# Whole-number weights in fp32r, and batch boundaries written in another order, in a two-layer cross-attention kernel

## The chip, the cores and the metric

The kernel runs on one core of a Trainium2 chip. The metric is the device time of one execution in microseconds, the median of the runs. "Spacing" below is the distance from one instruction's start to the next one's start on the same engine.

## The reference, cut to what matters

`x` is (4, 512, 256), the context (4, 1601, 192). Layer 0 is cross attention with 8 heads of width 256, an output product, a residual and a layer norm. Layer 1 is self attention (16 heads of width 16), cross attention to the same context (16 heads of width 16), and a gated feed-forward of width 1024. Each weight of layer 1 goes through a fake quantisation.

```python
def fake_quant_w(w, n_bits=NBITS):          # NBITS = 8
    levels = 2 ** n_bits - 1
    mn = jnp.min(w)
    mx = jnp.max(w)
    delta = (mx - mn) / levels
    zp = jnp.round(-mn / delta)
    wq = jnp.clip(jnp.round(w / delta) + zp, 0, levels)
    wdq = (wq - zp) * delta
    return w + jax.lax.stop_gradient(wdq - w)

def linear(x, w, b=None):
    y = x @ fake_quant_w(w).T
    return y if b is None else y + b

# layer 0
score = jnp.einsum('bhqd,bhkd->bhqk', Q, K) / math.sqrt(D)
attn = jax.nn.softmax(score, axis=-1)
out = ctx @ Wo + img_embed                   # then layer norm, gamma, beta
# layer 1
x = cross_attn(layernorm(x), layernorm(x), q1_w, k1_w, v1_w, o1_w, o1_b) + x
x = cross_attn(layernorm(x), context, q2_w, k2_w, v2_w, o2_w, o2_b) + x
x = geglu_ff(layernorm(x), w1, b1, w2, b2) + x
```

A dequantised weight is thus a whole number (`wq - zp`, from -255 to 255) times one step `delta` for the whole weight.

## The kernel before, in words

Every engine has its own hand-written program, and they meet at semaphores. All work below is on the one core.

**Setup.** TensorE multiplies the weights of layer 0 together (`scr_a`, `wb`). GpSimd quantises the weights of layer 1 in pieces of 1024 columns, six passes a piece (the loop that ends in L650 to L652), while layer 0's batch 0 already runs. The feed-forward weights are then parked in HBM (`parked`), because layer 0 needs the space, and brought back at L513 and L514 (`w_back`).

**Layer 0.** A loop over 4 batches. For a batch: a first `q_project` (L769), 16 chunks of maxima over 402 keys each (two products, L783 and L784; VectorE reduces each, L1333), the rows of maxima (L791), then 8 heads of 13 key tiles. A head's tile has score products (L800 to L804), exps on ScalarE (L1102, L1103), their low part and sum on VectorE (L1360, L1362), value products (L812 to L816), and inside it the chunks of the next head. A head ends with a reciprocal (L1381). These products are fp32r pairs of a high and a low part. At the end of a batch TensorE makes 13 value tiles (L867 to L871) and 8 key tiles (L879 to L883) of layer 1's cross attention, five products each; ScalarE and VectorE split the keys into three bf16 parts in `stk`, SyncE stores them in 12 pieces (L432, `stack_kx`), then TensorE does the output product of the batch (`ut` x `wb`, L888). VectorE begins the next batch at the loop's head by waiting for all 12 stores, with the first split of the queries (L1320 to L1328) behind that wait. SyncE fetches the next batch's context, key rows, projections and x for every batch, the last one too.

**Layer 1.** 32 units: 16 of self attention (4 query heads of one batch, 4 key tiles each), then 16 of cross attention (13 key tiles each), 272 tiles in all. In each tile TensorE does four score products of 512 columns (L1042), between them chunks of maxima of the next unit (L1000, reduced by VectorE at L1539), then the values of the tile before (L1026); ScalarE takes the exps (L1221) with the constant scale `DH1 ** -0.5`. The end of a unit has copies of the maxima's rows on ScalarE (L1198) before the next unit's first score. The rest of the work is put into tiles by a table, `PLACE`: for each batch the turned rows of a norm (`t`, transposes L905, evacuated by ScalarE with the norm's scale and bias, L1139, into fp32 `xt1`), projections from them (`q`, `k`, `x`, and gate `g` and hidden `h` of the feed-forward, all `project`, L917; self values `v`, L926), output products (`o`, L936) and the feed-forward's output (`y`, L948). Gates are evacuated by ScalarE (L1170), hidden ones by VectorE (L1523). `project` multiplies fp32 by fp32: two products of 512 columns, for each of which the trace shows two instructions. Before the units come the self stages of batches 0 and 1 (place `BEFORE`); behind them, in the tail, the hidden projections and output of batch 2 (`LATE`) and all of batch 3's feed-forward. SyncE stores the three bf16 parts of a projection in 12 DMAs (L471) and loads queries and keys of the next units (L484, L494).

The names in the change: `s[...]` are semaphores, `NB` 4 batches, `KT` 13 key tiles, `FC` 8 pieces of 128 of the feed-forward, `bank(n)` a PSUM bank.

## Time and profile before

| what | value |
|---|---|
| median of 3 runs | 3004.63 us (3005.21, 2996.49, 3004.63) |
| profiled execution, its own time | 2998.24 us |
| its span in the trace | 2996.5 us |
| PE busy | 2712.6 us, 91% |
| PEld busy | 1646.2 us, 55% |
| DVE busy | 2084.7 us, 70% |
| ACT busy | 1293.1 us, 43% |
| POOL busy | 359.0 us, 12% |
| chain that ended last | PE 76%, DVE 12%, SPq 3%, DMA 3%, issue 3%, ACT 2% |

PE is TensorE's matrix product, PEld its weight loads, which overlap it, DVE is VectorE, ACT ScalarE, POOL GpSimd, SP SyncE (SPq its issuing of DMAs). Times in the trace are in us from the span's start. The clock that the profile calls granted is TensorE's, as a share of 2.4 GHz. In this execution the value products at the end of layer 0's batches begin at 447.66, 832.58, 1216.29 and 1601.38 us, the self units run from 1747 to about 2077, the cross units to about 2911, the tail to 2996.5.

### The profile page before, as it was taken

The page shows a single profiled execution, that of the slowest core. Times are in us where ns is not written, and L with a number is a line of the kernel's source. Part 1 is how long each engine was busy: PE and PEld are TensorE (multiplying, and loading weights), DVE is VectorE, ACT ScalarE, POOL GpSimd, SP SyncE. Part 2 cuts the span into 40 slices and gives each one's busy share as a digit, 9 for nine tenths or more (in the row PEclk, how much of TensorE's full clock was granted, in tenths as well). Part 3 has the DMA queues.
Part 4 walks back from the last instruction along what each step waited for, and adds up shares of the span by engine and source line. Part 5 has one row for each costly group of instructions (what it writes and reads, how often), then busy time and mean ns, then how long its engine had stood idle before and what let it go on. Part 6 is the DMA issues. An engine that isn't in the chain of part 4 may idle for free.

```text
span 2996.5 us, 36756 instructions
## 1 busy us (share of the span) xinstructions
PE 2712.6 (91%) x12260; PEld 1646.2 (55%) x12260; DVE 2084.7 (70%) x3781; ACT 1293.1 (43%) x2307; POOL 359.0 (12%) x212
## 2 busy tenths in 40 slices
PE   4698998999989999899998378889999899899899
PEld 3576877787778777777777213333323233233225
DVE  3799875888757887578885477667677566566532
ACT  0132342333323333333333146664576656656661
POOL 2798002000020000200002100010100000000000
PEclk7899998999989999899999679998999999999999
DMA  8000303001030010200102333433232113212100
GB/s 257 8 14 7 138 11 113 4 7 40 11 109 8 7 40 11 110 8 7 40 11 98 113 110 102 113 90 76 59 84 70 40 32 73 43 32 70 31 10 20
DMA packets 129530, 167.00 MB, mean 56 GB/s; under 512 B 40006, under 2 KB 103307, under 8 KB 127568
## 3 DMA queue, kind: packets, MB, share of 16 engines
q1 hardware_dynamic: 128880, 164.68, 19.1%
q8 instruction: 81, 1.33, 0.2%
q0 software_dynamic: 512, 0.53, 0.1%
q14 instruction: 57, 0.47, 0.0%
HBM read 108.55 MB, written 60.56 MB: 56 GB/s over the span
## 4 chain that ended last, share of the span: by engine, by line
PE 76%; DVE 12%; SPq 3%; DMA 3%; issue 3%; ACT 2%; DVEq 0%; POOL 0%; ACTq 0%; POOLq 0%
PE ps L1026 8%; PE ps L1000 7%; PE ps L1042 6%; PE ps L917 5%; PE ps L783 3%; PE ps L784 3%; PE ps L812 3%; DVE nmp L1539 3%; PE ps L769 3%; PE ps L813 3%; PE ps L800 3%; PE ps L804 3%; PE ps L814 3%; PE ps L802 3%; PE ps L816 3%; PE ps L815 3%
## 5 line engine op out<-in xcount | busy, mean ns | idle before, releaser
L1221 ACT ACTIVATE pe<-ps 128x512 f32<-128x512 f32 x1088 | 583.4, 601 | 330.2 <-PE ps L1042 327.0
L1539 DVE TENSOR_REDUCE nmp<-ps 128x1 f32<-128x401 f32 x1024 | 510.3, 567 | 265.7 <-PE ps L1000 265.4
L1102 ACT ACTIVATE pt<-ps 128x512 f32<-128x512 f32 x416 | 248.7, 598 | 908.4 <-PE ps L804 846.6
L1000 PE MATMUL ps<-ks,qs 96*128 96x401 bf16 (+1 forms) x1280 | 423.2, 360 | 49.1 <-DVE nm L1539 19.0
L1042 PE MATMUL ps<-qs,ks 104*128 104x512 bf16 x1088 | 410.2, 390 | 47.1 <-ACT pe L1221 36.2
L1360 DVE TENSOR_TENSOR acc<-acc,pt 128x512 f32<-128x512 f32 x384 | 278.6, 726 | 198.2 <-ACT ph L1103 191.0
L1000 PEld LDWEIGHTS ps<-ks,qs 96*128 96x128 bf16 x1280 | 125.5, 98 | 352.0 <-DVE nmp L1539 199.0
L1362 DVE TENSOR_TENSOR pl<-pt,ph 128x512 fp32r<-128x512 f32 x416 | 300.7, 723 | 0.0
L1333 DVE TENSOR_REDUCE nmp<-ps 128x1 f32<-128x402 f32 x512 | 272.1, 568 | 9.6 <-PE ps L784 4.5
L1042 PEld LDWEIGHTS ps<-qs,ks 104*128 104x128 bf16 x1088 | 104.6, 98 | 276.4 <-ACT pe L1221 167.9
L1103 ACT ACTIVATE ph<-ps 128x512 fp32r<-128x512 f32 x416 | 246.7, 593 | 0.0
L783 PE MATMUL ps<-cA_hi,qa_hi 128*128 128x402 f32 x512 | 191.3, 374 | 47.7 <-DVE qbm L1328 47.7
L1026 PE MATMUL ps<-pe,vg 128*32 128x512 f32 x1664 | 229.9, 622 | 0.1
L1539 DVE TENSOR_REDUCE nm<-ps 128x1 f32<-128x512 f32 x256 | 157.4, 682 | 72.2 <-PE ps L1000 71.9
L812 PE MATMUL ps<-ph,keyhl 128*128 128x512 f32 x416 | 181.6, 436 | 8.8 <-DVE pl L1362 8.8
L784 PE MATMUL ps<-cBm,qmm 65*128 65x402 f32 x512 | 188.8, 369 | 0.0
L800 PE MATMUL ps<-qa_hi,cA_hi 128*128 128x512 f32 x416 | 176.8, 425 | 3.2 <-DVE qbm L1349 3.1
L603 POOL TENSOR_SCALAR cBm<-rawB 1x1601 fp32r<-1x1601 int32 x5 | 29.1, 5814 | 1224.8 <-PE ps L883 1211.4
L804 PE MATMUL ps<-qbm,cBm 67*128 67x512 f32 x416 | 165.6, 398 | 0.0
L813 PE MATMUL ps<-pl,keyhl 128*128 128x512 f32 x416 | 165.0, 397 | 0.0
L814 PE MATMUL ps<-ph,keylo 128*128 128x512 f32 x416 | 164.5, 395 | 0.0
L802 PE MATMUL ps<-qa_hi,cA_lo 128*128 128x512 f32 x416 | 164.1, 394 | 0.0
(215 smaller groups left out, 4223.5 us busy)
## 6 DMA issues: line engine op xcount, KB each, us to landing
ks<-stack_kx SPq DMA_DIRECT2D x64, 364.0 KB, 5.5
stack_kx<-stk SPq DMA_DIRECT2D x48, 416.0 KB
abuf<-scr_a SPq DMA_DIRECT2D x34, 256.0 KB, 2.6
rB<-rden_d SPq DMA_DIRECT2D x32, 256.0 KB, 4.5
ks<-stack_k SPq DMA_DIRECT2D x64, 112.0 KB, 2.3
vc<-values_x SPq DMA_DIRECT2D x16, 416.0 KB, 9.6
stack_q<-stg SPq DMA_DIRECT2D x48, 128.0 KB
stack_k<-stg SPq DMA_DIRECT2D x48, 128.0 KB
```

The costliest lines, as they stand in the source:

```text
L783: pe.matmul(o, qa_hi[p][:, span(P * q, P)], cA_hi[:, span(MC0 * c, MC0)], start=True, stop=False)
L784: pe.matmul(o, qmm[p][0:DB + 1, span(P * q, P)], cBm[0:DB + 1, span(MC0 * c, MC0)], start=False, stop=True).then_inc(s["w_full"], 1)
L800: pe.matmul(o, cA_hi[:, key], qa_hi[p][:], start=True, stop=False)
L812: pe.matmul(bank(2), keyhl[:, k, 0:P], e[:], start=first, stop=False)
L1000: pe.matmul(bank(CHUNK_BANKS[slot % CHUNK_DEPTH], kn), qs[0:MROW, u % QSLOTS, i, span(P * q, P)], ks[0:MROW, key_slot(u, i), span(k0, kn)] ...
L1026: mm = pe.matmul(ps[span(32 * i, 32), VALUE_BANK, :], v, pe1[:, (tile + i) % 8, :], start=(k == 0), stop=(k == tiles_of(u) - 1))
L1042: pe.matmul(bank(SCORE_BANKS[n % SCORE_DEPTH]), ks[0:NSTK, key_slot(u, i), span(P * k, P)], qs[0:NSTK, u % QSLOTS, i, :], start=True, stop ...
L1221: sc.activation(pe1[:, n % 8, :], ps[:, SCORE_BANKS[n % SCORE_DEPTH], :], ACT.Exp, scale=DH1 ** -0.5) \
L1333: dve.tensor_reduce(nmp[:, i // 4, i % 4:i % 4 + 1], ps[:, 4 + (2 + i) % 4, 0:MC0], AX.X, ALU.max, negate=True).then_inc(s["w_free"], 1)
L1360: dve.tensor_tensor(acc[:], acc[:], pt[:, k % 2, :], ALU.add)
L1362: dve.tensor_tensor(pl[k % 3][:], pt[:, k % 2, :], ph[k % 3][:].bitcast(F32), ALU.subtract) \
L1539: dve.tensor_reduce(dst, ps[:, o, 0:m], AX.X, ALU.max, negate=True).then_inc(s["c_free"], 1)
```

## The change

Two parts.

**Weights and turned rows.** The weights `wq1`, `wk1`, `wv1`, `wq2`, `w1` (now four tensors `ff1`) and the cross attention's key and value weights stay whole numbers, which fp32r holds exactly. Their steps are applied later: in a per-partition column `fold` as the scale of the exps, in the scale of the evacuations of values and gates, in the hidden bias and `w2`. The turned rows are kept as two fp32r tensors: ScalarE writes the high part `xhi`, and a new VectorE step, `turned_low`, one tile later computes the fp32 value again from PSUM and subtracts. A projection is four fp32r products. The key and value products of layer 0's batch end are three in place of five.

**Order.** At a batch's end the first 6 values come first, then the keys with the second half of the heads ahead, then 7 values; that half has a semaphore of its own (`ky_stored`). The next batch's first projection, chunks and rows are written into the end of the batch before, the chunks between the output products from the twelfth pair on. The last batch is written out by itself, without fetching or splitting what follows it. Batch 1's self stage moves from before the units into units 0 to 2 (`EARLY`), turns stand two tiles apart, other places move by one to four tiles. In SyncE's tile loop the stores come first and the loads for the unit after next at the third tile; the wait for the parked weights moves to the first gate projection; `vc` has one buffer in place of two.

```diff
+V_FIRST = 6
+KV = [("v", n) for n in range(V_FIRST)] + [("k", n) for n in range(LOOP_TILES)] + [("v", n) for n in range(V_FIRST, KT)]
+KV_BANKS = (0, 1, 4, 5)
+FIRST_MAX = 12
...
-SELF_AT = {2: 0, 3: 12}
-CROSS_AT = {0: 25, 1: 42, 2: 60, 3: 74}
+SELF_AT = {1: -12, 2: 2, 3: 14}
+EARLY = {"a.t0": 0, "a.t1": 2, "a.q0": 4, "a.q1": 5, "a.k0": 6, "a.k1": 7, "a.v0": 9, "a.v1": 10}
+CROSS_AT = {0: 28, 1: 43, 2: 60, 3: 76}
 FF_AT = {0: 124, 1: 176, 2: 228}
 NORM_PARTS = 4
...
     p = SELF_AT.get(b)
-    for name, d in (("a.t0", 10), ("a.t1", 11), ("a.q0", 12), ("a.q1", 14), ("a.k0", 16), ("a.k1", 18),
+    for name, d in (("a.t0", 9), ("a.t1", 11), ("a.q0", 13), ("a.q1", 15), ("a.k0", 17), ("a.k1", 19),
                     ("a.v0", 20), ("a.v1", 21)):
-        PLACE[b, name] = BEFORE if p is None else p + d
+        PLACE[b, name] = BEFORE if p is None else EARLY[name] if b == 1 else p + d
...
-                following = (b + 1) % NB
-                sp.wait_ge(s["ctx_hi"], b * 3 + 3)
-                settle(sp)
-                sp.wait_ge(s["ctx_lo"], b * 2 + 2)
-                settle(sp)
...
                     then(pool.tensor_scalar(q, part, col(1), ROUND, ALU.mult, ALU.add))
                     then(pool.tensor_scalar(q, q, -ROUND, col(2), ALU.add, ALU.add))
                     then(pool.tensor_scalar(q, q, 0.0, 255.0, ALU.max, ALU.min))
+                    if i in steps:
+                        then(pool.tensor_scalar(steps[i][:, n0:min(n0 + 1024, n)], q, col(3), None, ALU.add))
+                        continue
                     then(pool.tensor_scalar(q, q, col(3), col(0), ALU.add, ALU.mult))
                     then(pool.tensor_tensor(q, q, part, ALU.subtract))
                     then(pool.tensor_tensor(part, part, q, ALU.add))
...
+            for i, (cq, ck) in enumerate(((0, 1), (3, 6))):
+                then(pool.tensor_tensor(fold[:, i:i + 1], scale(cq), scale(ck), ALU.mult))
+            then(pool.tensor_scalar(fold[:], fold[:], DH1 ** -0.5, None, ALU.mult))
+            then(pool.tensor_scalar(ff1b[:, 0:FC], ff1b[:, 0:FC], qd[:, 1, STEP_FF1:STEP_FF1 + 1], None, ALU.mult))
...
-            with pe.Fori(0, NB) as b:
+            def first_project(b):
+
+                pe.wait_ge(s["xt_loaded"], b * 16 + 16)
+                pe.wait_ge(s["a_loaded0"], b * (4 * 16) + 16)
+                for i in range(2):
+                    for k in range(2):
+                        mm = pe.matmul(bank(4 + i), abuf[0][:, k, span(P * i, P)], xT[:, k, :],
+                                       start=(k == 0), stop=(k == 1))
+                    mm.then_inc(s["w_full"], 1)
+
...
+                    pe.wait_ge(s["rec_done"], b * H0 + 1)
+                if use > 5:
+                    pe.wait_ge(s["w_free"], b * (H0 * W_HEAD) + use - 3)
+                o = bank(4 + use % 4, MC0)
+                pe.matmul(o, qa_hi[0][:, span(P * q, P)], cA_hi[:, span(MC0 * c, MC0)], start=True, stop=False)
+                pe.matmul(o, qmm[0][0:DB + 1, span(P * q, P)], cBm[0:DB + 1, span(MC0 * c, MC0)],
+                          start=False, stop=True).then_inc(s["w_full"], 1)
+
...
-                        pe.wait_ge(s["v_evac"], b * KT + n - 3)
-                    o, key = bank(free[n % 4], D), span(P * n, P)
-                    pe.matmul(o, cA_hi[:, key], wvA_hi[:], start=True, stop=False)
-                    pe.matmul(o, cA_lo[:, key], wvA_hi[:], start=False, stop=False)
...
+                    if kind == "v":
+                        o, key = bank(KV_BANKS[pos % 4], D), span(P * n, P)
+                        pe.matmul(o, cA_hi[:, key], wvA[:], start=True, stop=False)
+                        pe.matmul(o, cA_lo[:, key], wvA[:], start=False, stop=False)
+                        pe.matmul(o, cB2[:, key], wvB2[:], start=False, stop=True).then_inc(s["v_mm"], 1)
...
+                pe.wait_ge(s["v_evac"], b * KT + KT)
+                if not last:
+                    first_project(b + 1)
                 pe.wait_ge(s["ut_done"], b * H0 + H0 + 1)
...
+                        n = BC * q + d - FIRST_MAX
+                        if not last and n >= 0:
+                            goal = min(4 * QT, (n + 1) * 2 // 3)
+                            for i in range(sent, goal):
+                                first_chunk(b + 1, i)
+                            sent = max(sent, goal)
                 mm.then_inc(s["o0_done"], 1)
...
+                if not last:
+                    for i in range(sent, 4 * QT):
+                        first_chunk(b + 1, i)
+                    first_rows(b + 1)
...
             def project(key, w, col):
 
                 o = begin_side(key)
-                wait_turned(key[0], key[1][0])
+                pe.wait_ge(s["x_lo"], TURN_INDEX[key[0], key[1][0] + ".t1"] + 1)
                 for k in range(2):
-                    mm = pe.matmul(bank(o), w[:, k, span(col, P)], xt1[:, k, :], start=(k == 0), stop=(k == 1))
+                    for part, x in enumerate((xhi, xlo)):
+                        mm = pe.matmul(bank(o), w(k, span(col, P)), x[:, k, :], start=(k + part == 0),
+                                       stop=(k + part == 2))
                 mm.then_inc(s["side_full"], 1)
...
-                sc.activation(xt1[:, k, :], ps[:, SIDE_AT[key], :], ACT.Identity, scale=lng[:, 2 * st, k:k + 1],
-                              bias=lng[:, 2 * st + 1, k:k + 1]).then_inc(side_free[SIDE_AT[key]], 1)
+                sc.activation(xhi[:, k, :], ps[:, SIDE_AT[key], :], ACT.Identity, scale=lng[:, 2 * st, k:k + 1],
+                              bias=lng[:, 2 * st + 1, k:k + 1]).then_inc(s["x_hi"], 1)
...
-                        sc.activation(pe1[:, n % 8, :], ps[:, SCORE_BANKS[n % SCORE_DEPTH], :], ACT.Exp, scale=DH1 ** -0.5) \
+                        sc.activation(pe1[:, n % 8, :], ps[:, SCORE_BANKS[n % SCORE_DEPTH], :], ACT.Exp,
+                                      scale=fold[:, is_cross(u):is_cross(u) + 1]) \
...
+                if not last:
+                    split_context_low(b + 1, rawA, rawB)
+                    dve.wait_ge(s["ky_stored"], b * ST_TILE + ST_TILE + 16)
+                    dve.wait_ge(s["k_lo"], b * LOOP_TILES + LOOP_TILES)
+                    settle(dve)
+                    first_head(b + 1)
                 dve.wait_ge(s["o0_done"], b + 1)
...
+            def turned_low(key):
+
+                st, k, n = LN_OF[key[1][0]], int(key[1][3]), TURN_INDEX[key]
+                dve.wait_ge(s["x_hi"], n + 1)
+                if n:
+                    dve.wait_ge(s["x_lo"], n)
+                dve.tensor_scalar(xt1[:], ps[:, SIDE_AT[key], :], lng[:, 2 * st, k:k + 1], lng[:, 2 * st + 1, k:k + 1],
+                                  ALU.mult, ALU.add).then_inc(side_free[SIDE_AT[key]], 1)
+                wait_side_free(dve, key)
+                dve.tensor_tensor(xlo[:, k, :], xt1[:], xhi[:, k, :].bitcast(F32), ALU.subtract).then_inc(s["x_lo"], 1)
+
```

**TensorE, the end of a batch in layer 0, before.** `wkB_lo` belongs to the key products, `wb` x `ut` is the output product; the loop's branch follows it.

```order
L883 MATMUL ps<-cB_90,wkB_lo 128x400
L885 REGISTER_ALU
L888 MATMUL ps<-wb,ut 128x256 x48
L757 REGISTER_ALU
L757 COMPARE_AND_BRANCH
```

The first projection (L769) and the chunks (L783, L784) stand at the loop's head, behind this branch and behind the whole output product.

**TensorE, the same place, now.** `wvA` and `wvB` belong to the last value tile, `abuf` x `xT` is the next batch's first projection, `cA_hi` x `qa_hi` and `cBm` x `qmm` its chunks.

```order
L928 MATMUL ps<-wvA,cA_hi 128x256
L929 MATMUL ps<-wvA,cA_lo 128x256
L930 MATMUL ps<-wvB_95,cB_98 128x256
L939 REGISTER_ALU
L788 ISA
L789 ISA
L792 MATMUL ps<-xT,abuf_109 128x512 x4
L942 REGISTER_ALU
L946 MATMUL ps<-wb,ut 128x256 x14
L801 ISA
L802 REGISTER_ALU
L803 ISA
L809 MATMUL ps<-cA_hi,qa_hi_117 128x402
L810 MATMUL ps<-cBm,qmm_125 128x402
L946 MATMUL ps<-wb,ut 128x256
```

The projection moved ahead of the output product, and after 14 of that one's 48 products the chunks are mixed in; TensorE waits there for VectorE's split of the projection.

**VectorE, the end of a batch, before.** `cA_lo` and `cB` are the next context's low parts, `x` the residual sum that needs the whole output product.

```order
L1421 TENSOR_TENSOR stk_121<-kr,stk_121 128x400 x2
L1268 ISA
L1269 TENSOR_TENSOR cA_lo<-rawA,cA_hi 128x1601
L1270 REGISTER_ALU
L1271 TENSOR_TENSOR cB_90<-rawB,cB_90 64x1601
L1425 ISA
L1426 TENSOR_TENSOR x_96<-x_96,ps 128x1024
L1304 REGISTER_ALU
L1304 COMPARE_AND_BRANCH
```

The next batch's split of queries came behind the residual sum and the branch.

**VectorE, the same place, now.**

```order
L1519 TENSOR_TENSOR stk_128<-kr,stk_128 128x400 x2
L1356 ISA
L1357 TENSOR_TENSOR cA_lo<-rawA,cA_hi 128x1601
L1358 REGISTER_ALU
L1359 TENSOR_TENSOR cB_98<-rawB,cB_98 64x1601
L1534 ISA
L1430 REGISTER_ALU
L1431 REGISTER_ALU
L1434 MEMSET qmm_125 1x512
L1434 MEMSET qmm_126 1x512
L1395 ISA
L1396 CAST qa_hi_117<-ps 128x512
L1397 REGISTER_ALU
L1398 CAST qb_121<-ps 128x512
```

The wait for six of the stores (L1534) and the next head's casts moved ahead of the residual sum.

**TensorE, a cross tile with a gate projection, before.** `w` is the first feed-forward weight, `xt` the turned rows.

```order
L1000 MATMUL ps<-ks,qs 128x401
L1042 MATMUL ps<-qs,ks 128x512
L1000 MATMUL ps<-ks,qs 128x401
L1026 MATMUL ps<-pe_145,vg_142 32x512 x4
L917 MATMUL ps<-xt_156,w_74 128x512 x2
L1042 MATMUL ps<-qs,ks 128x512
```

Between a tile's values (L1026) and the next tile's first score (L1042) stand the projection's two fp32 products, four instructions in the trace; now there are four fp32r products there, `xhi` and `xlo` with each of two weight tensors.

## Rows read from the trace of the kernel before

**Rows 1.** Windows; stretch, length, busy us of each engine (instructions), TensorE clock, DMA share, GB/s.

```profile
900.00:1200.00 300.00, 298.22 (x1290) 236.57 (x1289) 244.61 (x398) 109.57 (x201) 0.00 (x0) 1.00 0.06 16
2400.00:2700.00 300.00, 288.20 (x1433) 103.06 (x1431) 192.00 (x406) 174.15 (x309) 11.29 (x7) 0.98 0.20 45
```

**Rows 2.** Timeline of a cross tile: start, us, engine, line, op xcount [idle before <-releaser].

```profile
2209.24 2.14 ACT L1221 ACTIVATE pe<-ps 128x512 f32<-128x512 f32 x4 [0.98 <-PE ps L1042]
...
2209.41 2.50 DVE L1539 TENSOR_REDUCE nmp<-ps 128x1 f32<-128x401 f32 x5 [0.48 <-PE ps L1000]
```

**Rows 3.** Timeline of VectorE in a cross tile that has a gate projection.

```profile
2351.71 2.50 DVE L1539 TENSOR_REDUCE nmp<-ps 128x1 f32<-128x401 f32 x5 [2.29 <-PE ps L1000]
```

**Rows 4.** Timeline of TensorE: layer 0, the tail, the self values of batch 0.

```profile
1547.37 0.40 PE L800 MATMUL ps<-qa_hi,cA_hi 128*128 128x512 f32 x1
...
1547.61 0.39 PE L801 MATMUL ps<-qa_lo,cA_hi 128*128 128x512 f32 x1
...
2949.53 12.68 PE L917 MATMUL ps<-xt,w 128*128 128x512 f32 x29 [1.19 <-ACT xt L1139]
...
1682.71 3.62 PE L926 MATMUL ps<-wv,xt 128*128 128x256 f32 x16
```

**Rows 5.** Timeline of the tail: the multiplication on GpSimd and the last output product.

```profile
2925.14 4.51 POOL L712 TENSOR_TENSOR on<-on,rB 128x2048 f32<-128x2048 f32 x1 [93.81 <-DMA rB<-rden_d]
...
2933.46 7.07 PE L936 MATMUL ps<-wo,on 128*128 128x256 f32 x32
```

**Rows 6.** One line's instructions: ns min/median/max, first and last start, forms.

```profile
L1221 ACT ACTIVATE pe<-ps x1088: 577/597/685, 1747.6 to 2909.8; 128x512 f32<-128x512 f32 x182
...
L1170 ACT ACTIVATE act<-ps,ff1b x32: 671/687/688, 2341.2 to 2963.5; 128x512 f32<-128x512 f32 x32
...
L1139 ACT ACTIVATE xt<-ps,lng x24: 767/777/782, 1671.8 to 2948.6; 128x512 f32<-128x512 f32 x24
```

**Rows 7.** Timeline of the joint between two cross units.

```profile
2226.74 1.92 ACT L1198 ACTIVATE qs<-ps 8x1024 bf16<-8x1024 f32 x2
...
2227.82 0.39 PE L1042 MATMUL ps<-qs,ks 104*128 104x512 bf16 x1
```

**Rows 8.** Timeline from batch 0's keys and values to batch 1's scores, by engine.

```profile
447.66 0.28 PE L867 MATMUL ps<-wvA_hi,cA_hi 128*128 128x256 f32 x1
...
462.80 20.88 PE L888 MATMUL ps<-wb,ut 128*128 128x256 f32 x96
...
496.44 0.70 PE L783 MATMUL ps<-cA_hi,qa_hi 128*128 128x402 f32 x1 [9.03 <-DVE qbm L1328]
...
510.28 0.79 PE L800 MATMUL ps<-qa_hi,cA_hi 128*128 128x512 f32 x1 [0.78 <-DVE qbm L1349]
...
462.09 18.68 SPq L432 DMA_DIRECT2D stack_kx<-stk  x12
...
492.27 1.02 DVE L1310 MEMSET qmm<- 1x512 f32 x2 [7.24 <-DMA stack_kx<-stk]
```

**Rows 9.** Timeline of the opening of layer 1.

```profile
1690.18 7.88 SPq L471 DMA_DIRECT2D stack_k<-stg  x12
...
1705.48 1.94 PE L905 MATMUL ps<-identf,xn 128*128 128x128 f32 x8 [19.16 <-DVE xn L1460]
...
1725.96 9.65 DVE L1539 TENSOR_REDUCE nm<-ps 128x1 f32<-128x512 f32 x16
...
1746.96 0.61 PE L1042 MATMUL ps<-qs,ks 104*128 104x512 bf16 x1 [10.27 <-DMA w<-parked]
```

**Rows 10.** Timeline of VectorE: the reciprocals that end a head, in batches 0 and 1.

```profile
242.05 3.36 DVE L1381 RECIPROCAL rec<-ps 128x512 f32<-128x512 f32 x1 [2.01 <-PE ps L823]
...
290.93 3.36 DVE L1381 RECIPROCAL rec<-ps 128x512 f32<-128x512 f32 x1 [1.20 <-PE ps L823]
...
592.73 3.36 DVE L1381 RECIPROCAL rec<-ps 128x512 f32<-128x512 f32 x1 [0.57 <-PE ps L823]
...
633.49 3.36 DVE L1381 RECIPROCAL rec<-ps 128x512 f32<-128x512 f32 x1 [0.57 <-PE ps L823]
```

463 lines of the change are left out of this document (258 added, 205 removed).

## The prediction

> **What bounds the kernel now.** I read the busy shares of two stretches first, then single tiles, then the joints between stages. In layer 0 (900 to 1200 us) TensorE is busy for 298.2 of 300 us, and in the cross attention of layer 1 (2400 to 2700) for 288.2, with VectorE at 192.0 and ScalarE at 174.2 [rows 1]. So a matmul that goes is worth something where its neighbours don't hold the tile. Which engine holds a tile is read from one: four score matmuls and five chunks of the next unit's maxima, repeated every 2.98 us. VectorE reduces the five chunks in 2.50 and idles 0.48 before them, the whole 2.98; ScalarE works 2.14 and waited 0.98 ahead of it [rows 2]. Such a tile is a ring of TensorE's chunks and VectorE's reductions. A tile that also has a gate projection is another case: VectorE idles 2.29 us ahead of its reductions [rows 3], 1.8 more than without it, and that is the time of one projection on TensorE. A projection thus stands wholly on the path, though an engine other than TensorE paces the rest of the tile.
>
> **Projections.** In the tail 29 fp32 instructions of 512 columns take 12.68 us; without the last one's 0.59 that is 28 spacings of 0.432. The fp32r instructions of layer 0 start 0.24 apart (1547.37, 1547.61) [rows 4], 0.23 on average there. The profile counts four instructions for an fp32 projection (two products, each passed twice), and the changed one has four fp32r products: 4 x (0.432 - 0.23) = 0.80 us less for each of 88. A half of the self values has 8 instructions of 256 columns at 0.216 (3.62 us for 16 [rows 4]); at half of an fp32r 512 that becomes 0.12, so 0.78 less. By stage:
> - Units of cross attention: 24 gate, 16 hidden and 4 query projections, 44 x 0.80 = 35.4 less.
> - Self units: 12 projections and 4 halves of values, 9.6 + 3.1 = 12.7 less.
> - Tail: the first 8 save 6.4, but the next step but one, the output product at 2933.46, needs the multiplication on GpSimd, which ends at 2925.14 + 4.51 = 2929.65 whatever TensorE does [rows 5]. So 3.8 there, and 16 x 0.80 = 12.8 for the last batch: 16.6 less.
>
> **What is new for them.** Each turned half is now evacuated by ScalarE as the high part and twice handled by VectorE (scale and bias from PSUM, then the difference): two instructions of 512 columns, 0.69 us each but about 0.66 apart as such ones start in a row, 1.33. In a ring tile VectorE has 0.48 us idle, so 0.85 shows, for 20 turns in the loop: 17 more, and 2 more in the tail for two turns, less than their 2.7 since ScalarE works beside them. Bounds: 0 (all in idle time, as [rows 3] would allow) and 27 (nothing hidden).
>
> **The exps.** Their scale was a constant and is now a column. The same 512 columns take 597 ns with constants, 687 with a bias column and 777 with a scale and a bias column [rows 6], so I take 0.09 for a scale column, 0 and 0.18 as its bounds. In a ring tile 4 x 0.09 fits into ScalarE's 0.98 idle. It shows at the unit's end, where the last exps, then two copies of 1.92 us, then the next unit's first score follow each other [rows 7]: five exps, 0.45 us, 31 times, and once at the end: 15. The Trainium skill, "ScalarE: Activation LUTs", section "What ACT_TABLE_LOAD costs", says that each per-partition pointer operand adds about 93 ns to an ACTIVATE; the three rows agree to 3 ns. By that rule with every exp on the path it would be 1088 x 0.093 = 101 us, which is the first rival.
>
> **Boundaries of layer 0.** Now, from the first value product at 447.66, TensorE does values and keys for 15.1 us, then 96 instructions of ut x wb for 20.88 (from 462.80), then the next batch's first projection, and waits 9.03 us for VectorE until 496.44; chunks and rows follow until the next scores at 510.28, 62.6 us in all [rows 8]. VectorE came late because it waited for the twelve key stores (SyncE issues them from 462.09 in 18.68 us, it resumes at 492.27 [rows 8]). The change makes half of the keys first and waits for those six stores alone. By estimate these keys are ready by 457 (VectorE is in the last head until 452 and takes about 1 us for each of four pieces); six stores take half of 18.68, 9.3, and about 5 to land, so 472, and the splits of the first head end near 476. On TensorE: three products in place of five (9 us in place of 15, though VectorE's splits of the keys set the end near 461), projection 3.7, the first 28 instructions of ut x wb 6.1, so 471; it waits some 5 us; the other 68 take 14.8 and the 16 chunks 5.8 to 10.7, and maxima and rows 3. A chunk is two products of 402 columns: 0.36 us by the 0.23 of 512, but 0.67 after the wait now, (510.28 - 496.44 - 3) / 16, where the granted clock is at its lower level, 1.2 GHz. Next scores at 500 to 504, +52 to +56 in place of +62.6: 7 to 11 less, three times, **26**. Bounds 0 (the stores land as late as now, the wait swallows it) and 45 (no wait, full clock).
>
> **Opening of layer 1.** Unit 0's first score now stands at 1746.96 after 10.27 us for the parked weights; batch 1's stage ran before the units, from VectorE's norms after 1691 by way of the transposes at 1705.48 [rows 9]. The wait moves to the first gate projection, hundreds of us later. Batch 0's keys are stored by 1698 (1690.18 + 7.88) and loaded by about 1705; the 16 chunks, held by VectorE's 9.65 us, and the rows take 11.4, so 1717; the last batch fetches no following context, key rows or x, which opens layer 1 some 6 us earlier: 1711. **35 less**, bounds 25 and 40. What batch 1 needs comes back in units 0 to 2: two turns (about 0.5 each), four projections at 0.92 and two halves of values at 0.96, 6.6 on TensorE; and SyncE now sends a projection's 12 stores, 7.88 us like those of [rows 9], ahead of the next unit's key loads, in units of only four tiles: 7 more by estimate. **14** together, bounds 6 and 30.
>
> **GpSimd.** A head of batch 0 takes 48.88 us between reciprocals (242.05, 290.93) where a later head takes 40.76 (592.73, 633.49) [rows 10]: 8.1 too long, while GpSimd quantises the weights; with the head before it I put it at 15. The change drops two of its heavier passes for most of the weights: **9** less, bounds 0 and 14. More, smaller loads of the first feed-forward weights add 1.5 at the start.
>
> **Sum**, against the profiled execution's own 2998.2: -35.4 - 12.7 - 16.6 + 19 + 15 - 26 - 35 + 14 - 9 + 1.5 = -85, 2913. The median of the runs is 3004.6, 6 above that execution, the lowest is 2996.5; I say **2915**.
>
> **Rivals.**
> 1. The longer exps set the pace and the kernel is slower. Mechanism: ScalarE becomes the ring's last engine, in tiles with side work above all. All 1088 on the path at 0.09 cost 98 in place of 15, which gives 2998, no change; at 0.18, since no row has a scale column alone, 196, so about 3096. It decides where the exps cost more than the 15 + 85 of the sum and the 9 of the measurement, 109 us or 0.10 each if all are on the path. For it: [rows 7], where they are. Against it: ScalarE's 0.98 idle in [rows 2], which even 4 x 0.18 would not fill. Chance 0.04, half of it at each price.
> 2. VectorE holds the tiles, so the shorter projections in units buy nothing: -48 is lost, 2963. For it: the pace of [rows 2]. Against it: 2.29 idle in [rows 3]. Chance 0.12.
> 3. The boundaries bring nothing: the first head's wait moves into the middle of ut x wb, the clock falls, and the six stores land late. 2941. For it: the same DMA queue and the same half clock after a wait as now. Chance 0.18, with smaller shortfalls of the opening counted here.
> 4. Better on all sides: turns hide in idle time (-17), the boundaries give 40 (-14): 2884. Chance 0.12.
> 5. It does not change what it says, since an fp32r product could be passed as often as an fp32 one. The 0.24 spacing of products of the same size in layer 0 speaks against it [rows 4]. It would add four more passes for each projection, 88 x 1.7: 3130. Chance 0.01.
>
> **How the numbers follow.** My forecast has 0.53. The range 2880 to 2955 takes in the forecast with its bounds added as independent ones (about 35 either way), rivals 3 and 4, and the nearer part of 2; outside are rivals 1 and 5, most of 2 and the tails of the rest, about 0.2. A measurement of this kernel tells about 0.3%, 9 us, from no change: faster 0.95, same 0.02, slower 0.03.
>
> **What would show it.** Projection instructions 0.23 apart; gate tiles 4.0 us in place of 4.8; exps of 687 ns (not 597, not 777) with ring tiles still at 2.98; tiles with a turn about 0.85 longer; unit 0's first score near 1678 (1711 less boundaries and GpSimd); next scores 52 to 56 us after the first value product. Unit 0 later than 1700, ring tiles above 3.1, or gate tiles at 4.8 would make the forecast wrong.

## The result, and the profile after

The changed kernel takes 2962.11 us (2958.25 to 2966.35, 4 runs), the kernel before 3001.58 in the same sessions: a ratio of 0.987, 95% interval 0.9847 to 0.9893, so 39 us faster. The forecast was 2915 with a range of 2880 to 2955: the direction was right, the size forecast was more than twice what came, and the time lies outside the range. The profiled execution took 2960.65, its span is 2958.9.

Where the difference lies is read from the first instruction of each stage in both traces (in the last column what my terms gave for each):

| stage | before, us | after, us | change | forecast |
|---|---|---|---|---|
| start to the first value product of layer 0's batch 0 | 447.7 | 444.0 | -3.7 | -7.5 |
| three boundaries, first value product to next scores | 62.6, 62.6, 63.4 | 53.7, 55.4, 55.4 | -24.1 | -26 |
| heads of batches 1 to 3 | 965.0 | 958.3 | -6.7 | 0 |
| last boundary to unit 0's first score | 145.6 | 110.5 | -35.1 | -35 |
| units 0 to 15, self attention | 329.8 | 389.8 | **+60.0** | +17 |
| units 16 to 30, cross attention | 799.5 | 781.9 | -17.6 | -20 |
| unit 31 and tail, to the span's end | 120.2 | 109.8 | -10.4 | -13.5 |

All stages but one come within 7 us of their forecast. The self units alone are 43 us behind theirs.

First the stages that came as said. A gate projection in a cross tile, then the next tile, in the timeline of the changed kernel:

```profile
2340.20 0.50 PE L990 MATMUL ps<-xhi,w 128*128 128x512 f32 x1
...
2340.53 0.40 PE L990 MATMUL ps<-xlo,w 128*128 128x512 f32 x1
...
2340.77 0.40 PE L990 MATMUL ps<-xhi,w 128*128 128x512 f32 x1
...
2341.44 0.78 ACT L1256 ACTIVATE act<-ps,ff1b,qd 128x512 f32<-128x512 f32 x1 [1.05 <-PE ps L990]
...
2341.84 2.50 DVE L1669 TENSOR_REDUCE nmp<-ps 128x1 f32<-128x401 f32 x5 [1.63 <-PE ps L1077]
...
2342.11 2.41 ACT L1308 ACTIVATE pe<-ps,fold 128x512 f32<-128x512 f32 x4
...
2344.34 0.50 PE L990 MATMUL ps<-xhi,w 128*128 128x512 f32 x1
```

Four products, 0.23 apart once the first has started (the first takes 0.33); from this projection to the next, one tile, 4.14 us where it was 4.8 and 4.0 was forecast. VectorE's idle time ahead of its five reductions fell from 2.29 [rows 3] to 1.63. The exps start after the gate's evacuation, which now has two columns (a scale and a bias) and takes 0.78. A ring tile on VectorE, and the exps by their line:

```profile
2231.90 2.50 DVE L1669 TENSOR_REDUCE nmp<-ps 128x1 f32<-128x401 f32 x5 [0.48 <-PE ps L1077]
```

```profile
L1308 ACT ACTIVATE pe<-ps,fold x1088: 669/687/748, 1678.2 to 2884.2; 128x512 f32<-128x512 f32 x182
```

The ring still turns in 2.98 us (2.50 and 0.48), as in [rows 2], with exps of 687 ns in place of 597 [rows 6]. One column more costs 90 ns, as the trace of before had it for a bias. The Trainium skill, "ScalarE: Activation LUTs", section "What ACT_TABLE_LOAD costs", states about 93 ns for each per-partition pointer operand, and this trace agrees to 3 ns. The longer exps do not lengthen the ring.

The end of batch 0, TensorE and then the next scores:

```profile
458.54 0.58 PE L928 MATMUL ps<-wvA,cA_hi 128*128 128x256 f32 x1 [3.82 <-DVE kr L1527]
...
463.18 5.48 PE L792 MATMUL ps<-xT,abuf 128*128 128x512 f32 x8 [0.75 <-ACT vst L1205]
468.50 6.21 PE L946 MATMUL ps<-wb,ut 128*128 128x256 f32 x28
475.79 0.45 PE L809 MATMUL ps<-cA_hi,qa_hi 128*128 128x402 f32 x1 [1.09 <-DVE qbm L1404]
```

```profile
497.74 0.50 PE L865 MATMUL ps<-qa_hi,cA_hi 128*128 128x512 f32 x1 [0.78 <-DVE qbm L1426]
```

and VectorE at the same place:

```profile
466.26 5.31 DVE L1359 TENSOR_TENSOR cB<-rawB,cB 64x1601 fp32r<-64x1601 f32 x1
471.63 1.02 DVE L1434 MEMSET qmm<- 1x512 f32 x2
```

The wait that I had put at 5 us before the first chunk is 1.09: TensorE was itself late. It had waited 3.82 us for VectorE (until 458.54), and the value products and the projection behind that wait ran at the lower clock (granted 0.58 from 458.5 to 468.5; the projection's 8 instructions take 5.48 us, 3.70 in the kernel before). VectorE was ready at 471.63, as said (472), though held by its own work and not by the stores: its split of `cB` ran to 471.57. That split takes 5.31 us beside GpSimd, which works until 469.90, and 1.82 at 57.45 us, where GpSimd is idle. The 16 chunks then stand between pairs of the output product, and the next scores come at 497.74, 53.7 us after the first value product (444.0). Unit 0's first score stands at 1677.34, where I had 1678:

```profile
1677.34 0.61 PE L1119 MATMUL ps<-qs,ks 104*128 104x512 bf16 x1 [1.11 <-ACT qs L1285]
```

In the tail the first output product still waits for GpSimd, as said:

```profile
2899.91 4.51 POOL L741 TENSOR_TENSOR on<-on,rB 128x2048 f32<-128x2048 f32 x1 [95.81 <-DMA rB<-rden_d]
...
2904.57 1.75 PE L1011 MATMUL ps<-wo,on 128*128 128x256 f32 x7 [1.47 <-POOL on L741]
```

Now the self units. Windows of the stretch from unit 0 to unit 16, in the kernel before and in the changed one (columns as in [rows 1]):

```profile
1747.00:2076.70 329.70, 293.06 (x1344) 99.68 (x1344) 240.53 (x528) 196.36 (x339) 23.78 (x8) 0.92 0.31 84
...
1677.30:2067.10 389.80, 311.73 (x1384) 109.09 (x1384) 261.90 (x556) 226.10 (x352) 23.75 (x8) 0.85 0.29 82
```

So TensorE now idles 78 us in place of 37. It is also busy 19 us longer, at a mean granted clock of 0.85 in place of 0.92; by my terms its own work had changed by -12.7 + 6.6 us. What it waited for, in the same stretch (us in all, times, longest):

```profile
PE ps L1077 <- DVE nm L1669: 19.0, 27, 2.3
PE ps L1077 <- DMA ks<-stack_k: 16.2, 2, 8.2
PE ps L1119 <- ACT pe L1308: 13.3, 18, 1.9
PE ps L1077 <- DMA qs<-stack_q: 10.8, 4, 4.0
```

and in the kernel before, 1747 to 2076.7:

```profile
PE ps L1000 <- DVE nm L1539: 17.8, 23, 2.4
PE ps L1042 <- DMA w<-parked: 10.3, 1, 10.3
PE ps L1042 <- ACT pe L1221: 8.3, 16, 1.8
```

The 10.3 us for the parked weights end at 1746.96, where this stretch begins, and do not count in it. New are 29 us of waits for DMAs, for keys and queries of the next unit (16.2 + 10.8, and 2.0 for `stack_x`). There were none for these before. One of the two long ones in the timeline of the changed kernel, all engines:

```profile
1726.24 0.42 PE L1119 MATMUL ps<-qs,ks 104*128 104x512 bf16 x1
...
1727.12 3.63 SPq L494 DMA_DIRECT2D stack_k<-stg  x6
...
1728.10 1.29 DVE L1669 TENSOR_REDUCE nm<-ps 128x1 f32<-128x512 f32 x2
1730.87 1.19 SPq L517 DMA_DIRECT2D ks<-stack_k  x2
...
1734.69 0.61 PE L1077 MATMUL ps<-ks,qs 96*128 96x512 bf16 x1 [8.03 <-DMA ks<-stack_k]
...
1736.94 1.94 PE L1103 MATMUL ps<-pe,vself 128*32 128x512 f32 x8
```

VectorE finishes a low part of a key projection of batch 1 (L1632) at 1727.09. SyncE stood waiting for just that, and then issues six stores in 3.63 us; only then come the loads of two key heads (1730.87), and TensorE resumes at 1734.69. These heads are batch 0's, stored long before: nothing ahead of them in the queue was needed for them. TensorE had reached their chunk at 1726.7 and waited 8.03 us. Its next instructions take 0.61 to 0.64 us where they take 0.38 at the full clock, and eight value products 1.94 in place of 1.07; the granted clock from 1734.7 to 1740.4 is 0.54. The other long wait, 8.21 us, ends at 1945.55, behind the stores of a cross query projection of batch 0. In both cases the stores stand in the first tile of a unit, where SyncE also issues key loads, behind them.

### The profile page after: what moved, and what is told of

It reads as the page before. It is cut to its first block, busy times and chain, and to the rows that moved or that the text cites. A ratio compares the mean times of both kernels' runs of the same rounds, so it can differ in the third digit from the quotient of the medians.

```text
span 2958.9 us, 36204 instructions
## 1 busy us (share of the span) xinstructions
PE 2637.4 (89%) x12092; PEld 1614.5 (55%) x12092; DVE 2106.5 (71%) x3834; ACT 1378.1 (47%) x2304; POOL 317.5 (11%) x184
## 4 chain that ended last, share of the span: by engine, by line
PE 71%; DVE 17%; ACT 5%; issue 3%; DMA 3%; SPq 2%; POOL 0%; DVEq 0%; ACTq 0%; POOLq 0%
PE ps L1103 7%; PE ps L1077 6%; PE ps L1119 6%; DVE nmp L1669 4%; DVE nm L1669 3%; PE ps L880 3%; PE ps L865 3%; PE ps L869 3%; PE ps L881 3%; PE ps L834 3%; PE ps L882 3%; PE ps L867 3%; PE ps L868 3%; PE ps L866 3%; PE ps L884 3%
## 5 line engine op out<-in xcount | busy, mean ns | idle before, releaser
L1308 ACT ACTIVATE pe<-ps,fold 128x512 f32<-128x512 f32 x1088 | 671.6, 689 | 290.4 <-PE ps L1119 285.2
L1077 PE MATMUL ps<-ks,qs 96*128 96x401 bf16 (+1 forms) x1280 | 430.9, 367 | 103.8 <-DMA ks<-stack_k 36.5
L881 PE MATMUL ps<-pl,keyhl 128*128 128x512 f32 x416 | 165.0, 397 | 0.0
L866 PE MATMUL ps<-qa_lo,cA_hi 128*128 128x512 f32 x416 | 163.4, 393 | 0.0
L868 PE MATMUL ps<-qb,cB 128*128 128x512 f32 x416 | 163.4, 393 | 0.0
L884 PE MATMUL ps<-pl,keyhl 128*128 128x512 f32 x416 | 163.2, 392 | 0.0
```

The costliest lines, as they stand in the source:

```text
L881: pe.matmul(bank(2), keyhl[:, k, 0:P], f[:], start=False, stop=False)
L1077: pe.matmul(bank(CHUNK_BANKS[slot % CHUNK_DEPTH], kn), qs[0:MROW, u % QSLOTS, i, span(P * q, P)], ks[0:MROW, key_slot(u, i), span(k0, kn)] ...
L1308: sc.activation(pe1[:, n % 8, :], ps[:, SCORE_BANKS[n % SCORE_DEPTH], :], ACT.Exp, scale=fold[:, is_cross(u):is_cross(u) + 1]) \
```

## The experiments

Theory Q: SyncE's new order makes loads late, TensorE waits and then runs at the lower clock. Rival W: batch 1's stage, put into short units, costs more work and more waits on the engines than I had for it. Each time below is the median against the kernel before, timed on the same chip; "self" is the stretch from unit 0's first score to unit 16's, "cross" from there to unit 31's, "rest" from there to the last matmul's end (105.6 in the changed kernel), each of the profiled execution. Stages that are untouched agree between executions to about 2 us, the start to within 7.

**x1, loads first.**

```diff
-                    for key in SPLITS:
-                        if PLACE[key] + 2 == now:
-                            store_stack(key)
                     if k == 0 and u >= 1:
...
-                    if k == 2 and u >= 1:
+                    if k == (2 if u == 2 else 0) and u >= 1:
...
                             store_output(b)
+                    for key in SPLITS:
+                        if PLACE[key] + 2 == now:
+                            store_stack(key)
```

> The changed kernel, with SyncE's tile loop in the old order: key loads ahead of the stores, and the loads for the unit after next at a unit's first tile (at the third only in unit 2, where batch 1's keys are not stored before). The stretch from unit 0's first score to unit 16's, 389.9 us in the changed kernel, is 45 us longer than I had it. Theory Q (queue: loads wait behind stores that wait for VectorE, TensorE waits for keys and queries 29 us and then runs at the lower clock): this stretch falls to 345 to 360, the whole to about 2925. Rival W (work: batch 1's stage in the units costs its place on TensorE and VectorE whatever SyncE does): the stretch stays above 375, the whole above 2950.

2933.82, ratio 0.978 (0.9764 to 0.9796). Self 359.4, 30.4 less; cross 779.9. TensorE's waits in the self units of x1, and its window:

```profile
PE ps L1077 <- DVE nm L1669: 20.7, 29, 2.3
PE ps L1119 <- ACT pe L1308: 13.3, 18, 1.9
...
PE ps L1077 <- DMA ks<-stack_k: 1.5, 2, 1.2
```

```profile
1684.50:2043.90 359.40, 304.91 (x1385) 106.44 (x1385) 260.94 (x556) 225.65 (x352) 24.23 (x8) 0.89 0.32 90
```

The waits for DMAs are gone but for 1.5 us, the clock is 0.89, and TensorE is busy 6.8 us less for the same work. 359.4 is at the upper end of Q's range. But 359.4 is still 29.6 above the kernel before and 12.6 above my terms, so Q is not all of it.

**x2, only the stores behind the loads, and x3, only the loads at the first tile.** The two halves of the diff above.

> The changed kernel, with only the stores moved behind the loads in each tile of SyncE's loop; the loads for the unit after next stay at the third tile. Theory Q: most of the gain of the run before, since the 8 us waits are loads behind stores in the same tile: 389.9 falls to 355 to 370. Rival W: no change within 5 us.

> The changed kernel, with only the loads for the unit after next moved from the third tile to the first (unit 2 excepted); stores stay ahead of loads. Theory Q: it takes away the query waits (10.8 us) and the key waits of two heads at most, not the two waits of 8 us: 389.9 falls to 375 to 385. Rival W: no change within 5 us.

x2: 2938.75, ratio 0.9797 (0.978 to 0.9813), self 371.4, 18.4 less. x3: 2945.89, ratio 0.9818 (0.98 to 0.9836), self 375.2, 14.6 less. Together 33, and x1 has 30. x2's self is just above its range, x3's just in it. But x2's profiled execution (2948.64) is the slowest of its four, 10 above their median, so its stretch reads too long. By the ratios the halves save 22 and 16, and both together 27: they overlap, and the stores behind the loads bring most of the gain, as Q had it. In the traces x2 keeps no wait for keys above 1.1 us but one for queries of 4.13, and x3 keeps the two key waits (8.66 and 9.10) and has hardly one for queries (0.18).

**x4, batch 1's stage before the units again**, with the new queue, and **x5**, the same with x1's queue.

```diff
-SELF_AT = {1: -12, 2: 2, 3: 14}
+SELF_AT = {2: 2, 3: 14}
...
-        PLACE[b, name] = BEFORE if p is None else EARLY[name] if b == 1 else p + d
+        PLACE[b, name] = BEFORE if p is None else p + d
...
             load_key_heads(1, range(G))
+            for n in range(4, 8):
+                store_stack(SPLITS[n])
...
-            for b in range(1):
+            for b in range(2):
```

> The changed kernel, with batch 1's self stage back before the units, SyncE's loop unchanged. The opening gets longer by 20 to 35 us (from 110.5 between the last value products of layer 0 and unit 0). Theory W: the stretch from unit 0 to 16 falls by more than 35, to 355 or less, and the whole stays or gets faster. Theory Q: it falls only by batch 1's own waits and work, 15 to 25, to 365 to 375, since batches 2 and 3 meet the same order of stores and loads, and the whole is 5 to 15 slower.

x4: 2960.58, ratio 0.9873 (0.9856 to 0.9889), level with the changed kernel. The opening grows by 22.0 (132.5), self falls by 21.7 to 368.1. That is within Q's 15 to 25; W wanted over 35. The whole did not get 5 to 15 slower, as Q had it: it stayed level, as W had it.

> Run x1 (loads ahead of stores) with batch 1's self stage back before the units. In x1 the stretch from unit 0 to unit 16 is 359.4 us, against 329.8 before the change and 347 by the terms of my sum. If batch 1's stage costs what I had for it on the engines (about 7 us of TensorE's time), the stretch falls to 350 to 354 and the opening grows by 22: the whole 12 to 15 slower than x1. If its work in units of four tiles costs much more (side bank, VectorE's splits, waits on ScalarE), the stretch falls to 340 or less and the whole is level with x1.

x5: 2944.32, ratio 0.9816 (0.9799 to 0.9832), 10 slower than x1. Self 350.5, 8.9 less, opening 131.6. With the loads ahead, batch 1's stage costs 9 us in the units and saves 21 before them. The other 13 of x4's 22 are the queue's. W falls as the main cause, and is real as a smaller one.

**x6, a constant scale for the exps.**

```diff
-                        sc.activation(pe1[:, n % 8, :], ps[:, SCORE_BANKS[n % SCORE_DEPTH], :], ACT.Exp,
-                                      scale=fold[:, is_cross(u):is_cross(u) + 1]) \
+                        sc.activation(pe1[:, n % 8, :], ps[:, SCORE_BANKS[n % SCORE_DEPTH], :], ACT.Exp, scale=1e-7) \
```

> Run x1 with a constant as the scale of layer 1's exps in place of the column (the constant is 1e-7, so the attention weights of layer 1 are not the reference's). My term: 15 us in all, 7 of them in cross units 16 to 30 and 7 in the self units, x1 faster by 15. Rival: each exp's 0.09 is on the path, 98 us in all, 70 of them in the cross units. Exps of 597 ns again either way.

2921.77, ratio 0.9751 (0.9735 to 0.9768). Self 354.3 and cross 775.7, 5.1 and 4.2 less, by the ratios 9 in all, by the medians 12. The prediction's first rival, 98 on the path, is out; my 15 was a little high.

**x7, fp32 projections.**

```diff
                 for k in range(2):
-                    for part, x in enumerate((xhi, xlo)):
-                        mm = pe.matmul(bank(o), w(k, span(col, P)), x[:, k, :], start=(k + part == 0),
-                                       stop=(k + part == 2))
+                    mm = pe.matmul(bank(o), w(k, span(col, P)).bitcast(F32), xhi[:, k, :].bitcast(F32),
+                                   start=(k == 0), stop=(k == 1))
```

> Run x1 with each projection as two fp32 products again (whole-number weights and the high part of the turned rows, read as fp32; the low part is left out of these products but still computed). My term: cross units 16 to 30 longer by 35, self units by 13, the tail by 16 to 17: 65 in all. Rival: VectorE or ScalarE holds these tiles, so the units lengthen by less than half of that, 24 or less.

2988.13 (2986.36 to 2999.41, 10 runs), ratio 0.9971 (0.996 to 0.9982). Cross 816.6, 36.7 longer where I had 35; rest 121.0, 17.0 longer where I had 16.6; self 366.4, 7.0 longer. There are 16 projections in these units of x1 (12 as in the kernel before, and batch 1's four), so my 0.80 each would give 12.8; the halves of values, which this run leaves as they are, do not count. The rival, that VectorE holds these tiles, is out.

**x8, no low part.** VectorE's `turned_low` is left out, ScalarE releases the side bank, and the products read `xhi` twice.

```diff
-                    for part, x in enumerate((xhi, xlo)):
+                    for part, x in enumerate((xhi, xhi)):
...
-                    if PLACE[key] + 1 == now and key in TURN_INDEX:
-                        turned_low(key)
```

> Run x1 without the low part of the turned rows: VectorE's two instructions for each half are left out, and the projections use the high part twice, so they cost TensorE the same. My term: 0.85 us for each of 20 turns in the loop, 8 to 9 us in cross units 16 to 30 and as much in the self units, and 2 in the tail: 19 in all. Rival: hidden, less than 5 in all. A third reading: more than 15 in the self units, if the later release of the side bank there holds the steps behind it.

2905.92, ratio 0.9701 (0.9685 to 0.9718): by the ratios 24 less, by the medians 28. Cross 7.0 less, where I had 8.5; self 343.3, 16.1 less, twice my 8.5. Why twice is seen tile by tile. Of the ten low parts in the self units five fall in a unit's last tile, where VectorE has no chunks, and these tiles are as long without them (4.80 and 4.39 us). The other five tiles get shorter by 1.1, 2.5, 2.9, 1.5 and 2.8 us, 10.8 of the 16.1; the rest comes in tiles without a low part and was not followed. One of the five, in which VectorE makes the low part of batch 3's first turned half, here in x1:

```profile
1819.46 0.80 DVE L1614 TENSOR_SCALAR xt<-ps,lng 128x512 f32<-128x512 f32 x1
...
1820.30 0.69 DVE L1617 TENSOR_TENSOR xlo<-xt,xhi 128x512 fp32r<-128x512 f32 x1
1820.90 3.08 DVE L1669 TENSOR_REDUCE nm<-ps 128x1 f32<-128x512 f32 x5
...
1821.65 0.39 PE L1077 MATMUL ps<-ks,qs 96*128 96x512 bf16 x1 [1.36 <-DVE nm L1669]
...
1822.74 1.93 PE L1103 MATMUL ps<-pe,vself 128*32 128x512 f32 x8
...
1824.61 1.11 PE L981 MATMUL ps<-identf,xn 128*128 128x128 f32 x4
```

and the same tile without the low part:

```profile
1805.97 5.46 DVE L1660 TENSOR_REDUCE nm<-ps 128x1 f32<-128x512 f32 x9
...
1810.01 1.06 PE L1105 MATMUL ps<-pe,vself 128*32 128x512 f32 x8
...
1811.01 0.66 PE L981 MATMUL ps<-identf,xn 128*128 128x128 f32 x4
```

In this tile VectorE's reductions stand end to end (nine in 5.46 us), so the two instructions of the low part (1.4 us) go wholly into the ring: TensorE waits 1.36. That is not all. After this wait the values take 1.93 for 1.06 and the transposes 1.11 for 0.66, at the lower clock (granted 0.65 from 1821.6 to 1826.5). The tile is 7.49 us long, 4.57 without the low part: 2.9 for 1.4 of VectorE. The third reading, the later release of the side bank, is not separated by this run, since the bank is released earlier too; in the tile shown TensorE waits for a reduction, not for the bank.

**x9, the low parts in tiles without chunks.** Places only: the turned halves stand one tile ahead of a self unit's last tile, and projections and outputs after them.

```diff
-SELF_AT = {1: -12, 2: 2, 3: 14}
+SELF_AT = {1: -12, 2: 1, 3: 17}
...
+PLACE.update({(0, "b.o0"): 28, (0, "b.o1"): 31, (0, "b.t0"): 42, (0, "b.t1"): 46, (0, "b.x0"): 47, (0, "b.x1"): 49,
+              (1, "b.o0"): 41, (1, "b.o1"): 43, (1, "b.t0"): 50, (1, "b.t1"): 54, (1, "b.x0"): 55, (1, "b.x1"): 57})
```

> Run x1 with the turned halves of batches 2 and 3 and of the cross stages of batches 0 and 1 moved, so that each low part falls into a self unit's last tile, where VectorE has no chunks to reduce (projections and output products move with them). If the low part costs its 1.4 us because it stands between two reductions that TensorE's chunks wait for, and brings the lower clock after that wait, then 8 of the 10 low parts of the self units get hidden: the stretch from unit 0 to 16 falls from 359 to 345 to 350. If it is plain time of VectorE or the later release of the side bank, it stays within 4 us of 359.

2931.22, ratio 0.9763 (0.9743 to 0.9782), within x1's interval; self 361.4, so a miss. My expectation had a wrong premise: five of x1's ten low parts stood in such tiles already and cost nothing. Three tiles in which a half is turned did get short (3.80 us), but others grew by as much (one by 7.4): norms, projections and outputs moved too. The run does not separate these and says only that this placing brings nothing in the self units. Its profiled execution is also the slowest of its four (2938.27).

**x10, the low part on GpSimd**, **x11, the steps in the queries** (the exps have a constant scale again), **x12, both.**

```diff
+                if TURN_INDEX[key]:
+                    sc.wait_ge(s["x_lo"], TURN_INDEX[key])
+                sc.activation(xt1[:], ps[:, SIDE_AT[key], :], ACT.Identity, scale=lng[:, 2 * st, k:k + 1],
+                              bias=lng[:, 2 * st + 1, k:k + 1]).then_inc(side_free[SIDE_AT[key]], 1)
...
+                pool.tensor_tensor(xlo[:, k, :], xt1[:], xhi[:, k, :].bitcast(F32), ALU.subtract) \
+                    .then_inc(s["x_lo"], 1)
```

```diff
+                    sc.activation(stg[n % STG][:, 0, :], ps[:, SIDE_AT[key], :], ACT.Identity, scale=fold[:, i:i + 1]) \
...
+                    dve.scalar_tensor_tensor(sr[n % 2][:], ps[:, SIDE_AT[key], :], fold[:, i:i + 1],
+                                             stg[n % STG][:, 0, :], ALU.mult, ALU.subtract) \
```

> Run x1 with the low part taken from VectorE: ScalarE evacuates the turned half a second time in fp32 (0.78 us), GpSimd subtracts. Leaving the low part out (x8) gave 28 us. If VectorE's time between reductions is the price, this run gets 18 to 25 of them, with ScalarE's second evacuation inside its idle time; if ScalarE or the exchange of the side bank holds as much, under 8; if GpSimd's reads slow VectorE's reductions beside them, between.

2925.29, ratio 0.9753 (0.9737 to 0.9769), 8 less than x1: self 350.1, 9.3 less, cross 779.6, unchanged. I had expected 18 to 25, so this is the reading in between. In the self units it has more than half of x8's gain, in the cross units nothing. The waits in the cross units show where it goes:

```profile
PE ps L1134 <- ACT pe L1327: 32.1, 31, 5.7
PE ps L1092 <- DVE nmp L1677: 15.1, 17, 1.8
```

In x1 they are 26.4 for ScalarE's exps and 23.0 for VectorE. VectorE holds TensorE 7.9 us less, and ScalarE, with its second evacuation, 5.7 us more. That GpSimd's reads cost something beside this was not tested.

> Run x1 with the two steps folded into the queries (scale of ScalarE's high part, and VectorE's rest as scale and subtract in one instruction) so that the exps have a constant scale again. x6 gave 12 us with a constant; this should give the same 10 to 14, exps of 597 ns, and the queries' splits longer by 0.09. Rival: the longer VectorE instruction costs it back, under 4.

2921.78, ratio 0.9738 (0.9721 to 0.9754), 12 less than x1 by the medians, 13 by the ratios. Self 358.6 and cross 776.5 show 4 of it; the profiled execution (2928.49) is the slowest of the four, 7 above their median.

> Runs x10 and x11 in one kernel. If the two savings are at different places (a unit's joint; a reduction inside a tile) they add: 28 to 37 us below x1, about 2900. If both only shift which engine holds the self units, less than the larger of the two plus 4.

2911.14, ratio 0.9702 (0.9681 to 0.9723): 23 below x1, 51 below the changed kernel. They add (8 and 12 to 13), though not to the 28 that I had asked for.

**x13, the kernel before with SyncE's new order alone.**

```diff
+                    for key in SPLITS:
+                        if PLACE[key] + 2 == now:
+                            store_stack(key)
                     if k == 0 and u >= 1:
                         sp.wait_ge(s["qk1_done"], G * GRP0[u])
                         load_key_heads(u + 1, range(2, G))
+                    if k == 2 and u >= 1:
                         load_key_heads(u + 2, range(2))
                         load_queries(u + 2)
```

> The kernel before, with nothing changed but SyncE's tile loop in layer 1: stores ahead of loads, loads for the unit after next at the third tile. If the order of that queue costs what it costs by itself, the stretch from unit 0 to 16 (329.7 us) gets 20 to 35 longer. If it costs only together with batch 1's stage and the two-apart places, so that stores and loads meet in more tiles, it gets less than 15 longer.

3063.92, ratio 1.0207 (1.019 to 1.0224), 62 slower than the kernel before; self 396.8, 67 longer, cross 800.9. Its waits and its window:

```profile
PE ps L1001 <- DMA ks<-stack_k: 29.4, 5, 7.8
PE ps L1001 <- DMA qs<-stack_q: 21.0, 5, 5.4
PE ps L1001 <- DVE nm L1540: 12.3, 17, 2.4
```

```profile
1745.10:2141.90 396.80, 311.71 (x1345) 104.49 (x1345) 242.62 (x528) 198.28 (x339) 23.76 (x8) 0.85 0.26 70
```

This is the cause alone, in the other direction, and more than twice as large as in the changed kernel. I had expected 20 to 35. There are 57 us of waits for DMAs (29.4, 21.0 and 6.4 for `stack_x`), with a clock of 0.85 and 18.7 us more of busy TensorE for the same instructions. How often it strikes follows from the places. A projection is stored two places behind its own. In the kernel before five of the twelve stores in the self units (places 16, 20, 28, 32, 40) fall on a unit's first tile, ahead of the key loads, and five on its third, ahead of the query loads; x13 has five waits for keys, each in one of these five units, and five for queries at the start of the same units, four of which are 4.9 to 5.4 us long. In the changed kernel only two of sixteen fall on a first tile (places 8 and 44), and its two waits for keys are in these two units.

**x14, x1 with the old places; x15, x12 with them.** `SELF_AT`, `CROSS_AT` and their distances as before, batch 1 still in the units.

> Run x1 with the places of batches 2 and 3's self stages and of the cross stages' parts back to those of the kernel before; batch 1's stage stays in units 0 to 2. In x1 6 to 7 us of the stretch from unit 0 to 16 (359.4) are not accounted for by projections, low part, exps and batch 1's stage. If the places are their cause, 352 to 354; if not, within 3 of 359, or more, as turns now stand in neighbouring tiles.

2941.81, ratio 0.9794 (0.9776 to 0.9811). Self 357.8, within 3 of x1; cross 789.2, 9 longer. This does not clear the places, since the old ones bring a wait of their own in the self units, which x1 does not have:

```profile
PE ps L990 <- DVE xlo L1617: 11.1, 4, 3.3
```

With the turns in neighbouring tiles a projection waits for the low part of the second half.

> Run x12 (low part on GpSimd, steps in the queries) with those old places. x12's stretch from unit 0 to 16 is 349.7. If the places cost 6, this is the fastest of all, about 2905; if they cost nothing without the low part on VectorE, level with x12 within 3.

2912.23, ratio 0.9705 (0.9688 to 0.9721), level with x12: self 343.0, 6.7 less, cross 776.8, 4.9 more. Here the low part is GpSimd's and the waits for it come to 1.3 us, and the old places are worth the 6 that I had looked for in the self units; the cross units take most of it back. x12 and x15 are the fastest runs that leave nothing out, about 2912, and beat both kernels.

## Why the prediction was wrong

**The step that failed** is a term of the sum: "SyncE now sends a projection's 12 stores, 7.88 us like those of [rows 9], ahead of the next unit's key loads, in units of only four tiles: 7 more by estimate". I had seen the mechanism and gave it 7 us, for batch 1 alone. Taking the order back gives 30 (x1), and putting it into the kernel before costs 67 in the self units (x13). The 7.88 us were misread besides: the 12 stores of [rows 9] are those of two projections, and one projection has six, which take 3.63 us. Two things were missing. The price is not the time that the stores take to issue: `store_stack` first waits for VectorE's last part of that projection, in the same tile, so the loads behind it wait for that as well. That strikes wherever stores fall on a tile in which loads are issued, and not batch 1's alone: one of the two waits of 8 us stands behind a projection of batch 0. And a long wait of TensorE is followed by a stretch at the lower clock (granted 0.54 behind the 8.03 us). I had counted that clock at the boundaries of layer 0 and nowhere in the units.

**The bounds were too narrow**, 6 to 30 for that term with batch 1's work, where the runs give 30 and 9. My only rival for a smaller gain in the units (VectorE holds the tiles) was another mechanism. A rival "loads late", with 30 us (x1) to 67 (x13) in place of the 7 in the sum, would have stood at 2938 to 2975 and held the result.

**The low part** was the second mis-sized term: 17 for the loop was right in kind and in the cross units (7.0 for 8.5), but 16.1 for 8.5 in the self ones. An equal 0.85 for each was wrong there: the 0.48 us of idle time that I took off comes from a cross tile [rows 2], a low part in a unit's last tile costs nothing, and one in another tile 1.1 to 2.9, as reductions stand end to end there and the clock falls after the wait.

**The other terms.** Projections in the cross units (36.7 for 35.4) and the tail (17.0 for 16.6) held, those in the self units gave 7.0 for 12.8, about half; what the halves of values give was not measured. The exps cost 9 to 12 for 15. Batch 1's stage costs 9 in the units with the loads ahead, against 6.6 on TensorE by my count. Opening and boundaries: -35.1 for -35, -24.1 for -26. In the boundaries the parts were wrong and the sum right, which is luck: the wait was 1.1 for 5, and slower products made up for it. The start gave 3.7 for 7.5, but the same stretch varies by 7 between executions of the same code (444.0 in the changed kernel, 444.8 to 450.7 in the runs built on it), so GpSimd's term was not measured.

**What stays open.** x1's self units take 29.6 us more than those before. Batch 1's stage (+8.9, its own low parts and projections in it), the low parts of the other eight turns (by estimate 13 to 15 of the 16.1), the exps (+5) and the other twelve projections (-5 of 7.0) make 22 to 24; 6 to 8 are not explained, 9 to 11 if the halves of values gave the 3.1 that I had for them. The places hold part of it: x15 against x12 gives 6.7 for them. Why the shorter projections give only half in the self units is open. The gain of 6.7 in the heads of batches 1 to 3 was not forecast and not looked into.

## What to carry to other kernels

A queue that serves loads and stores in program order is a chain of its own: of every step that moves in it, read what the step itself waits for, not only how long it takes to issue, and ask which steps stand behind it. Count in how many tiles the two meet. Keep prefetches ahead of stores whose data is not ready. And price a wait of TensorE from rows on both sides of it: here slower products behind it added a third of its length (x13, 18.7 on 57 us) to as much again (the tile of x8).

## What the runs showed of the hardware

- The clock's share in a stall: in x13 the same matmuls (1345 records, 1344 in the kernel before) take 18.7 us more of busy time at a mean granted clock of 0.85 than at 0.92. In single tiles score products of 0.38 us take 0.63 behind a wait of 5 to 8 us, and value products 1.93 for 1.06 behind one of only 1.36 us.
- A wait counts as idle time, but part of its cost shows as busy time: of the 60 us that the self units grew by, 19 stand in TensorE's busy column. Whoever adds up the waits alone comes out too low.
- VectorE beside GpSimd, at the end of batch 0 in the changed kernel: the split of `cB` takes 5.31 us, and 1.82 in the setup, where GpSimd is idle. One of the splits of the keys (L1519) takes 4.03 us while GpSimd makes `cBm`, and its neighbours 0.56. DMAs run there too, so that GpSimd is the cause is not shown by itself.
